# A gated recurrence on eight cores: the own candidate's low halves begin at step 17 instead of step 15

**Profile.** How to read it: one execution, slowest core, us unless ns; L and a number is a source line. 1 busy time by engine, 2 the same in 40 slices (tenths; PEclk the granted TensorE clock), 3 DMA queues, 4 the chain that set the end, 5 groups by cost and what they waited for, 6 DMA issues and landing times.

```text
span 235.6 us, 13427 instructions; the slowest of 8 cores (230.0 to 235.6 us)
## 1 busy us (share of the span) xinstructions
PE 216.7 (92%) x6025; PEld 205.4 (87%) x6025; DVE 175.4 (74%) x420; ACT 149.6 (64%) x383; POOL 31.9 (14%) x47
## 2 busy tenths in 40 slices
PE   2489999999999999999999999999999999898993
PEld 0258888899988999999999999999999999898992
DVE  0466779738777787776667859999679997789975
ACT  3167285678878778795787557566466665475651
POOL 0010020002422223330000000000120333033210
PEclk9999999999999999999999999999999999999999
DMA  6999989400000000000000000000000000200010
GB/s 134 279 335 294 300 226 108 77 1 6 3 6 3 6 4 3 6 4 6 3 6 3 7 3 6 3 6 3 7 3 7 3 6 3 97 3 3 6 72 25
DMA packets 2793, 12.20 MB, mean 52 GB/s; under 512 B 560, under 2 KB 688, under 8 KB 1968
## 3 DMA queue, kind: packets, MB, share of 16 engines
q1 hardware_dynamic: 2016, 9.56, 12.7%
q0 software_dynamic: 576, 1.77, 5.3%
q10 hardware_dynamic: 144, 0.01, 0.0%
HBM read 12.04 MB, written 1.06 MB: 56 GB/s over the span
## 4 chain that ended last, share of the span: by engine, by line
PE 74%; DVE 10%; ACT 6%; DMA 4%; issue 4%; SPq 0%; DVEq 0%
PE own_bank L909 29%; PE past_bank L909 25%; PE spare L909 5%; PE own_bank L1021 5%; PE own_bank L1024 5%; PE own_bank L1027 5%; DMA ring<-w_in 4%; DVE peaks L653 2%; DVE h_hi L687 1%; DVE taken L679 1%; DVE rh_hi L663 1%; DVE past_kept L749 1%; ACT past_bank L442 1%; ACT cand L428 1%; ACT own_bank L473 1%
## 5 line engine op out<-in xcount | busy, mean ns | idle before, releaser
L909 PE MATMUL own_bank<-h_hi,w_store 128*128 128x65 f16 x1312 | 48.8, 193 | 2.3 <-DVE h_hi L687 1.5
L909 PE MATMUL past_bank<-past_x,w_store 128*128 128x64 f16 (+1 forms) x1248 | 49.1, 194 | 0.1
L909 PEld LDWEIGHTS own_bank<-h_hi,w_store 128*128 128x128 f16 x1312 | 43.6, 97 | 3.4 <-issue 3.2
L909 PEld LDWEIGHTS past_bank<-past_x,w_store 128*128 128x128 f16 x1248 | 42.2, 98 | 0.2 <-issue 0.2
L909 PE MATMUL past_bank<-past_h,w_store 128*128 128x64 f16 x896 | 34.8, 194 | 0.8 <-DVE past_h L611 0.4
L473 ACT ACTIVATE own_bank<-x_sums 128x260 f32<-128x260 f32 x84 | 32.5, 392 | 2.9 <-DVE x_sums L605 0.9
L909 PEld LDWEIGHTS past_bank<-past_h,w_store 128*128 128x128 f16 x896 | 30.0, 98 | 1.0 <-issue 1.0
L909 PE MATMUL own_bank<-rh_hi,w_store 128*128 128x65 f16 x720 | 26.8, 193 | 2.2 <-issue 1.2
L909 PEld LDWEIGHTS own_bank<-rh_hi,w_store 128*128 128x128 f16 x720 | 23.9, 97 | 2.8 <-issue 2.8
L1021 PE MATMUL own_bank<-x_parts,w_store 128*128 128x272 f16 x96 | 16.4, 298 | 7.0 <-DVE x_parts L632 6.3
L442 ACT ACTIVATE past_bank<-past_bias_seed 128x256 f32<-128x256 f32 x53 | 20.5, 387 | 1.7
(11 more groups left out here) (103 smaller groups left out, 354.4 us busy)
## 6 DMA issues: line engine op xcount, KB each, us to landing
ring<-w_in SPq DMA_DIRECT2D x6, 1024.0 KB, 15.4
past_x<-x_past_in POOLq DMA_DIRECT2D x4, 432.0 KB, 9.0
x_own<-x_own_in SPq DMA_DIRECT2D x2, 544.0 KB, 8.9
ring<-w_in SPq DMA_DIRECT2D x1, 768.0 KB, 10.0
out<-y SPq DMA_DIRECT2D x1, 520.0 KB, 3.6
out<-y SPq DMA_DIRECT2D x1, 390.0 KB, 2.5
ring<-w_in SPq DMA_DIRECT2D x1, 256.0 KB, 3.5
out<-y SPq DMA_DIRECT2D x1, 130.0 KB, 1.7
```

The source lines that it names most:

```text
L909: return nc.tensor.matmul(dst, weights, v, start=False, stop=True, skip_group_check=True)
```

**Timings so far.**

| what | value |
|---|---|
| time, median of three runs | 237.77 us (236.09 to 237.94) |
| profiled execution, its own time | 237.37 us |
| its span (slowest core, core 4) | 235.6 us |
| spans of the eight cores | 230.0 to 235.6 us |
| granted TensorE clock, mean of a core | 0.995 to 1.0 |
| PE busy | 216.7 us (92%) |
| VectorE busy | 175.4 us (74%) |
| ScalarE busy | 149.6 us (64%) |
| chain that ended last | PE 74%, VectorE 10%, ScalarE 6%, DMA 4%, issue 4% |

**Computes.**

```python
def step(h, inp):
    x_t, prop = inp
    comb = jnp.concatenate([x_t, h], axis=-1)
    z = jax.nn.sigmoid(comb @ Wz + bz)
    r = jax.nn.sigmoid(comb @ Wr + br)
    comb2 = jnp.concatenate([x_t, r * h], axis=-1)
    h_cand = jnp.tanh(comb2 @ Wh + bh)
    h_new = (1.0 - z) * h + z * h_cand
    h_next = jnp.where(prop, jnp.tanh(h_new @ Wp + bp), h_new)
    return (h_next, h_new)
_, ys = jax.lax.scan(step, h0, (xs, do_prop))
...
x = x + ys        # (2, 2048, 512), float32
```

**Modification.** The own candidate's product and the low half of the reset state that goes with it have three parts from step 17 on, where they had them from step 15 on. The pass into step 16 keeps its three parts (it still goes by `FULL_FROM`), and so do the gates from step 19.

```diff
-FULL_FROM, GATES_FULL_FROM = 15, 19
+FULL_FROM, CAND_FULL_FROM, GATES_FULL_FROM = 15, 17, 19
...
                 nc.vector.tensor_tensor(rh_hi, r_gate[:], h[:], ALU.mult).then_inc(rh_hi_ready, 1)
-                if n >= FULL_FROM:
+                if n >= CAND_FULL_FROM:
                     nc.vector.tensor_tensor(rh[:], r_gate[:], h[:], ALU.mult).then_inc(rh_ready, 1)
                     dve.wait_ge(rh_hi_ready, nth(n))
-                    dve.wait_ge(rh_ready, n - FULL_FROM + 1)
+                    dve.wait_ge(rh_ready, n - CAND_FULL_FROM + 1)
                     nc.vector.tensor_tensor(rh_lo, rh[:], rh_hi, ALU.subtract).then_inc(rh_lo_ready, 1)
...
             def own_candidate(n):
-                if n == FULL_FROM:
+                if n == CAND_FULL_FROM:
                     pe.wait_ge(w_lo_ready, lows_to(H_BLOCK + C))
                 pe.wait_ge(w_hi_ready, highs_to(H_BLOCK + C))
                 pe.wait_ge(seeded[C], nth(n))
                 pe.wait_ge(rh_hi_ready, nth(n))
-                own_product(own_sums[C], H_BLOCK + C, rh_hi, rh_lo, n >= FULL_FROM, rh_lo_ready, n - FULL_FROM + 1).then_inc(own_summed[C], 1)
+                own_product(own_sums[C], H_BLOCK + C, rh_hi, rh_lo, n >= CAND_FULL_FROM, rh_lo_ready, n - CAND_FULL_FROM + 1).then_inc(own_summed[C], 1)
```

**Effect.** The kernel needs nearly the same time, 0.47% more.

The changed kernel takes 238.31 us (median of 20 runs, 236.74 to 241.14), the kernel before, measured again beside it, 237.21 us (median of 20, 235.64 to 238.39). The ratio is 1.0047, with a 95% interval of 1.0028 to 1.0066: half a per cent slower, where 0.9% faster was forecast. A few disturbed runs, here and in the experiments, are in the medians and are left out of the ratios and of times given for a single run.

A forecast was written before the change was run, and what follows sets the result against it. TensorE and the chain from state through gates and candidate to next state were taken to bound steps 15 and 16 in turn. 0.97 + 1.10 = 2.07 us off 237.77 us gave 235.7 us, range 234.3 to 236.8 us.

The forecast's parts named there:

- Step 16 gains 0.97 us, step 15 gains 1.10 us.: Candidate chains: 32 fewer matmuls end step 16's sum 0.97 us earlier; step 15, at step 14's length, takes 1.10 us less.
- ScalarE's queue of seeds and past gates begins behind the candidate's tanh and moves with it.: Before step 17's reset gate, where VectorE waits 0.97 us: the queue shifts with the tanh, so 0.97 us is still counted.
- All on the path that sets the end, since every later step hangs on the state made here.: Steps 15 and 16 to the end: the whole 2.07 us shortens the run, from 237.77 to 235.7 us.
- a gain of 2.07 us: Sum of 0.97 us from step 16 and 1.10 us from step 15, counted whole in the end time.
- The way to a slower time that the prediction named: ScalarE's queue and past columns' work collide, plus a late TensorE stall: about 238.5 us; chance of over 1% slower 0.02.
- own gates held behind more seeds: Steps 15 and 16, in the slower case: an own gate comes up behind more seeds in each, by over 1.5 us.
- a stall of TensorE's issue on the path: Slower case's second condition: a late stall of TensorE's issue also falls on the path; no separate size given.

The follow-up runs named there:

- late hint: Changed kernel with TensorE's branch hint moved 129 instructions later, behind the last own pass and 43 ahead of the branch: 237.58 us, ratio 1.0071 to the kernel before.
- target farther: Kernel before, hint kept, with 32 more float32 matmuls (128 instructions) in the fallback that the final branch jumps over: 237.1 us, ratio 1.0004.

**Why the prediction was wrong.**

The main cause of the measured outcome: TensorE's final branch, which jumps over the unused fallback, takes 3.5 to 3.9 us on six of eight cores in the changed kernel, and 0.40 to 0.49 us on all eight in the kernel before. The change leaves out 64 matmuls and with them 64 weight loads. That moves all later code of TensorE up by 128 instructions, half a fetched block of 256, and the branch's prefetch hint comes to stand 0.5 to 1.0 us ahead of the next fetch instead of 2.3 to 3.6. There it failed on six of eight cores. The target isn't loaded when the branch is taken, a 16 KB instruction fetch starts about 1 us into the branch, and TensorE waits about 3.1 us longer for code. That is more than the 1.1 to 1.5 us that the shorter candidates save.

Four measurements show it. In the changed kernel with only the hint moved up by 99 instructions, the branch took 0.5 us on all cores and the ratio to before was 0.9954 [0.9922, 0.9987]. In the changed kernel with only the never-executed fallback shortened, so that the target lies nearer, it was again quick on all cores and the ratio was 0.9936 [0.9908, 0.9964]. The kernel before with its hint taken out had the slow branch on all eight cores and took 238.21 us beside 234.99, in one run of each. And with 128 waiting instructions put in at the start of the changed kernel, which give its end the old place in the blocks, the branch was quick on all eight cores, though the waits cost more than that gave back (ratio 1.0082). The reverse came out in part: the same waits at the start of the kernel before made its branch slow on two cores of eight, not six. So this place of the hint makes the long branch likely, and how likely isn't explained.

The Trainium skill, page "Runtime: NRT & Kernel Launch", section "Instruction fetch mechanics", says that code comes in 16 KiB blocks of 256 instructions, fetched in order, and that a taken branch to a target outside a window of two such blocks has to wait for its own fetch. Three kernels agree: in the changed kernel, with the target about 470 instructions away and two blocks on, the branch took 3.33 to 3.81 us without a hint; with the target 252 instructions away and in the next block, and the hint left where it failed on six cores, it took 0.40 to 0.50; and in the kernel before without its hint, with the target moved two blocks on, it took 3.33 to 3.73. A fourth doesn't by the count of the program: in the kernel before without its hint the target is in the next block, 13 instructions short of its end, and the branch took 3.27 to 3.90 us on all cores. Where blocks begin on the chip is known only to some tens of instructions, so this one leaves the rule open.

Point by point:

- "Step 16 gains 0.97 us, step 15 gains 1.10 us." Right for step 15, a little high for step 16. From reset product to update, step 15 took 2.12 us instead of 3.21 on the slowest cores, so 1.09 were gained; from there to the reset product of step 17 it was 10.25 us instead of 11.06, so 0.81 were gained. In the mean of the cores the two steps gave 1.83 us. Reading step 15 from its neighbour step 14, which had one part already, gave the right term, with some luck in it. Step 17 has three parts as well and takes 120.95 - 118.30 = 2.65 us for the same stretch in the kernel before; step 15's 3.21 held a gap of 0.38 us inside the candidate's matmuls too. In the changed kernel a gap of 0.40 us falls into past columns' work, where it doesn't delay the candidate.
- "ScalarE's queue of seeds and past gates begins behind the candidate's tanh and moves with it." Right: VectorE waited 0.98 us for step 17's reset gate, as before (0.97).
- "All on the path that sets the end, since every later step hangs on the state made here." This is the step that failed. The end also hangs on TensorE's branch behind the verdict, which no term of the sum held: 3.49 to 3.91 us on six of eight cores instead of 0.40 to 0.49. The work got shorter and the code moved; only the first was counted.
- That a gain of 2.07 us passes whole is a second, smaller miss of the same step. With the branch quick, the kernels measured 1.5 us (0.0064 of 236.9) and 1.1 us (0.0046 of 236.3) below the kernel before. The traces say the same: from the state of step 14 to that of step 31 it took 125.2 to 126.1 us in the mean of the cores in the five kernels with the candidates as before, and 123.7 to 124.5 in the six with the shorter ones, 1.5 us less between their means. From step 16 to step 31 the changed kernel took 112.62 us in the mean of its cores against 111.72 before, with more short gaps inside groups of matmuls (1.83 us a core against 0.59). With the target near and with the hint moved up, that stretch took 111.93 and 112.08 us, with gaps of 0.75 and 1.05 us. That these gaps are waits for code too is likely, as they come some 2 to 3 us after a fetch begins, but it wasn't tested. Taken together, 3.1 us lost and 1.1 to 1.5 gained make 1.6 to 2.0 us, and the changed kernel measured 1.1 us (0.0047 of 237.2) slower; the rest isn't accounted for.
- The way to a slower time that the prediction named, own gates held behind more seeds, didn't happen. Its second half, a stall of TensorE's issue on the path, was of the right kind, but was put in as a supplement to the first and at no place.

What stays open: how the sequencer serves a hint. All eleven kernels, the two of the change and nine edits of them, fit this reading, which none of them proves: a hint acts on the next block's fetch, and so it has to stand well ahead of it; where the branch follows with no such fetch between, or the fetch is already under way, it is served only sometimes. Six of the nine cores where it was served so show an extra fetch about 3.0 us ahead of the branch (one in the changed kernel, one with the late hint, four in the kernel before with 128 instructions ahead of it); the other three (one in the changed kernel, two in the kernel before with those instructions) show none, only the block's fetch 1.0 to 1.1 us after the hint, and on two further cores the branch was slow with that same lead (1.0 and 1.1 us). Which block a fetch brings isn't in the trace.

**What to carry to other kernels.**

Read the end of a span behind the last counted instruction too: there, branches and loads of registers run that no busy line shows, and the view of a branch's source line gives its duration. When a change adds or removes instructions ahead of a far branch with a prefetch hint, the code's place in its 256-instruction blocks changes as well; set the hint so that it leads the next block's fetch by 2 us or more (2.0 was enough on all eight cores, 0.5 to 1.0 was not), or bring the target nearer. Padding to restore a place isn't free: 128 instructions that each held two satisfied waits, 104 of them in a row, delayed TensorE's first input product to 12.54 us and step 4's state by 2.8 us in the changed kernel and 3.7 us in the kernel before.

**What the runs showed of the hardware.**

- The taken branch of TensorE took either 3.3 to 3.9 us or 0.40 to 0.50 us. In the slow case an instruction fetch began 0.9 to 1.6 us after the branch did, while it was still running; in the quick case the next fetch began when the branch was over, 1.0 us or more after its start. That the slow ones waited for their target's code is read from this and from the edits of hint and target.
- In all eleven kernels and on all cores the final branches of VectorE, ScalarE and SyncE took 45 to 72 ns.
- An instruction of TensorE with two waits that were long satisfied took about 0.11 us: in the kernel with 128 of them ahead, 103 in a row lie between 1.23 and 12.27 us, and each starts 0.106 us after the one before.
- TensorE's granted clock fell to its lower level (0.50) only at the end, some 2 us or more after the last of the 128x65 and 128x64 products. On the changed kernel's cores a mean clock of 0.99 instead of 1.00 came from the longer wait at the end and wasn't its cause. Two kernels that were profiled on another chip (target nearer, target farther) had 0.81 as well, on 14 of their 16 cores, for 4.6 to 15.1 us from 20 to 22 us on; their ratios are to the kernel before on that same chip.
